# Moving four small waits and reordering the tail of an aligned, gated mixture-of-experts block

### Which function is being tuned?

```python
D = sqrt(max(aa + bb - 2 * small @ large.T, 0))
R[i, j] = D[i, j] + min(R[i-1, j], R[i, j-1], R[i-1, j-1])   # dtw table
# walk back from the end; expanded[j] = sum of small[i] on the path
x = x + tanh(g_xattn) * expanded
X = layernorm(x)
shared = silu(X @ sW1 + sb1) @ sW2 + sb2
activation = sqrt(softplus(X @ routing_W.T + expert_bias))
combine = top-2 of activation, one-hot weighted
routed = sum_e combine[e] * (silu(X @ rW1[e] + rb1[e]) @ rW2[e] + rb2[e])
x = x + tanh(g_ffn) * (shared + routed)
```

### What was edited?

Waits: the second parts of the table's distances (rows 16 on) signal two shared semaphores instead of one each, and all are waited for at step 16. The two GpSimd subtractions of the second bias wait until the last comparison of the table. GpSimd's first low half comes after the gates, not before them. Masks: the transposed products of sequences 2 and 3 are issued before the straight ones of 2 and 3. Normalisers: their spread over partitions is a transpose instead of a matmul. Tail: `normalised(2)` comes after the gates, a seventh first layer is issued ahead of the first second layer, and the shared expert's four additions are made in two of 512 columns.

```diff
-            eng.dma_start(Dall[...], lane_rows[q, :, a:z, :]).then_inc(dall[q][c], 16)
+            eng.dma_start(Dall[...], lane_rows[q, :, a:z, :]).then_inc(tails_in[q % 2] if c else dall[q], 16)
...
             for part in range(2):
+                pool.wait_ge(left_r, NPAIR)
                 pool.wait_ge(b_part, 2 * part + 1)
                 low(b2rest[:, :], b2rest[:, :] if part else b2[:, :], b2part[:, part, :]).then_inc(b_part, 1)
...
+            pool.wait_ge(rt, 2)
             low_halves(0)
-            pool.wait_ge(rt, 2)
             low_halves(1)
             low_halves(2)
...
-            for k in range(B):     # per k: transposed product, then straight product
+            turned_alignment(0)
+            alignment(0)
+            turned_alignment(1)
+            alignment(1)
+            turned_alignment(2)
+            turned_alignment(3)
+            alignment(2)
+            alignment(3)
...
-                    mm = nc.tensor.matmul(pRB[:, S * k:S * k + S], rstd2[:, k:k + 1].to_broadcast([P, P]),
-                                          ident[:, :], start=True, stop=True)
+                    mm = nc.tensor.transpose(pRB[:, S * k:S * k + S], rstd2[:, k:k + 1].to_broadcast([P, P]), ident[:, :])
...
             hidden(HOLD)
+            hidden(HOLD + 1)
             pe.wait_ge(w2l_r, 2)
...
-                if s + HOLD + 1 < NE:
-                    hidden(s + HOLD + 1)
+                if s + HOLD + 2 < NE:
+                    hidden(s + HOLD + 2)
...
-                for q in range(QB):
-                    for c in range(2):
-                        if t == LAG * q + PARTED[c]:
-                            dve.wait_ge(dall[q][c], 16)
+                if t < LAG * QB and t % LAG == 0:
+                    dve.wait_ge(dall[t // LAG], 16)
+                if t == PARTED[1]:
+                    dve.wait_ge(tails_in[0], 16 * QB // 2)
+                    dve.wait_ge(tails_in[1], 16 * QB // 2)
...
-            normalised(2)
             dve.wait_ge(pw, 1)
...
+                    if s == SHARED and k % 2 == 0:
+                        dve.wait_ge(acc_r, B * (s - 1) + k + 2)
+                        both = bass.AP(pY[s][k].tensor, pY[s][k].offset, [list(pY[s][k].ap[0]), [1, 2 * DM]])
+                        nc.vector.scalar_tensor_tensor(out=xt[:, k:k + 2, :].rearrange("p k d -> p (k d)"), in0=both, scalar=outg[:, 1:2],
+                                                       in1=xt[:, k:k + 2, :].rearrange("p k d -> p (k d)"), op0=ALU.mult,
+                                                       op1=ALU.add).then_inc(acc_r, 2)
+                    if s == SHARED:
+                        continue
...
+            normalised(2)
             normalised(3)
             normalised(4)
```

More of the change, by code:

```diff
@@ L222, in build_kernel @@
         c_in = [sem(f"c_in{b}") for b in range(B)]
-        sent, dall, minus_r, xnT2_r = sem("sent"), [[sem(f"dall{q}{c}") for c in range(2)] for q in range(QB)], sem("minus_r"), sem("xnT2_r")
+        sent, dall, tails_in, minus_r, xnT2_r = sem("sent"), [sem(f"dall{q}") for q in range(QB)], [sem("tails_in0"), sem("tails_in1")], sem("minus_r"), sem("xnT2_r")
         w_in, gates_in, small_in, late_in = sem("w_in"), sem("gates_in"), sem("small_in"), sem("late_in")
@@ L311, in receive @@
             a, z = PARTED[c], PARTED[c + 1]
-            eng.dma_start(Dall[q::SIDE, LAG * q + a:LAG * q + z, 1:W + 1], lane_rows[q, :, a:z, :]).then_inc(dall[q][c], 16)
+            eng.dma_start(Dall[q::SIDE, LAG * q + a:LAG * q + z, 1:W + 1], lane_rows[q, :, a:z, :]).then_inc(tails_in[q % 2] if c else dall[q], 16)
         PARTED = (0, 16, HS)
@@ L981, in _, with turned_alignment @@
             pe.wait_ge(tok_ps, KT)
-            for k in range(B):
+            def turned_alignment(k):
                 pe.wait_ge(mask_r, k + 1)
@@ L990, in _, with alignment @@
                         mm.then_inc(turn_ps, 1)
+            def alignment(k):
+                pe.wait_ge(mask_r, k + 1)
                 nc.tensor.matmul(pE[k], mask[:, k, :], cts[:, 0, k, :], start=False, stop=False, skip_group_check=True)
@@ L1416, in gathered @@
                     dve.wait_ge(y_r, B * s + 2 * (k // 2) + 2)
-                    gate_of = outg[:, 1:2] if s == SHARED else gout[:, k, expert[s]:expert[s] + 1]
-                    nc.vector.scalar_tensor_tensor(out=xt[:, k, :], in0=pY[s][k], scalar=gate_of, in1=xt[:, k, :], op0=ALU.mult,
-                                                   op1=ALU.add).then_inc(acc_r, 1)
+                    if s == SHARED and k % 2 == 0:
[6 more added lines that the diff above has]
+                        continue
+                    nc.vector.scalar_tensor_tensor(out=xt[:, k, :], in0=pY[s][k], scalar=gout[:, k, expert[s]:expert[s] + 1],
+                                                   in1=xt[:, k, :], op0=ALU.mult, op1=ALU.add).then_inc(acc_r, 1)
+            normalised(2)
             normalised(3)
```

### What does the profiler show before the change?

How to read it: one execution, slowest core, us unless ns; L and a number is a source line. 1 busy time by engine, 2 the same in 40 slices (tenths; PEclk the granted TensorE clock), 3 DMA queues, 4 the chain that set the end, 5 groups by cost and what they waited for, 6 DMA issues and landing times.

```text
span 104.0 us, 2202 instructions; the slowest of 8 cores (102.9 to 104.0 us)
## 1 busy us (share of the span) xinstructions
PE 79.0 (76%) x581; PEld 57.5 (55%) x581; DVE 89.6 (86%) x558; ACT 64.3 (62%) x126; POOL 44.0 (42%) x90
## 2 busy tenths in 40 slices
PE   3989872339999635796866498768999999999930
PEld 3977862229866423255345396545554666558620
DVE  5569791999999999999999988879689999999880
ACT  0926839699135777329999900025579799999500
POOL 7758909840000006830124089300406488546830
PEclk9999996555899997558999999999999999999996
DMA  2969531879000000000000000000000000000023
GB/s 81 212 175 319 119 53 31 82 155 292 19 3 0 0 3 6 3 0 0 0 0 3 3 12 1 0 0 0 0 6 0 0 0 3 0 0 0 6 81 121
DMA packets 9280, 4.66 MB, mean 45 GB/s; under 512 B 4154, under 2 KB 9220, under 8 KB 9268
## 3 DMA queue, kind: packets, MB, share of 16 engines
q1 hardware_dynamic: 7716, 3.53, 14.8%
q10 hardware_dynamic: 1392, 0.85, 2.7%
q0 software_dynamic: 160, 0.14, 0.8%
HBM read 3.70 MB, written 0.79 MB: 43 GB/s over the span
## 4 chain that ended last, share of the span: by engine, by line
DVE 56%; ACT 12%; PE 11%; DMA 10%; issue 5%; POOL 1%; DVEq 1%; SPq 1%; POOLq 0%
DVE arena L1202 10%; DVE arena L1215 9%; DVE arena L1212 6%; DMA xt<-x 5%; DVE junk L1284 5%; DVE DF L1184 5%; ACT arena L733 4%; DVE LF L1189 4%; ACT Dall L740 4%; ACT turned L743 3%; DMA Dall<-lane_rows 3%; DVE arena L1352 2%; PE bank L1009 2%; DMA lane_rows<-dist 2%; PE bank L1068 1%
## 5 line engine op out<-in xcount | busy, mean ns | idle before, releaser
L1212 DVE TENSOR_TENSOR_SCAN arena<-arena,Dall 128x33 f32<-128x33 f32 x70 | 15.5, 221 | 2.2 <-DMA Dall<-lane_rows 2.2
L901 PE MATMUL bank<-DF,gather 128*128 128x128 f16 x64 | 11.0, 237 | 6.6 <-DVE LF L1189 6.6
L774 PE MATMUL bank<-ident,ones 128*128 128x128 f32 x66 | 11.6, 318 | 3.5 <-POOL ones L363 1.8
L1202 DVE TENSOR_TENSOR arena<-arena 128x32 f32<-128x32 f32 x70 | 13.9, 199 | 0.0
L1068 PE MATMUL bank<-w,Dall 128*128 128x256 f16 x108 | 13.1, 273 | 0.2 <-POOL Dall L415 0.2
L1418 DVE SCALAR_TENSOR_TENSOR xt<-bank,gout,xt 128x256 f32<-128x256 f32 x30 | 12.4, 477 | 0.7 <-PE bank L1068 0.7
L415 POOL TENSOR_TENSOR Dall<-turned,Dall 128x512 f16<-128x512 f32 x9 | 10.5, 1165 | 5.6 <-ACT turned L743 4.0
L1009 PE MATMUL bank<-xT,w 128*128 128x512 f16 x54 | 12.5, 380 | 0.3 <-ACT xT L538 0.3
L901 PEld LDWEIGHTS bank<-DF,gather 128*128 128x128 f16 x64 | 6.8, 107 | 10.7 <-DVE DF L1184 8.6
L774 PEld LDWEIGHTS bank<-ident,ones 128*128 128x128 f32 x66 | 10.3, 225 | 4.0 <-POOL ones L363 1.8
L1068 PEld LDWEIGHTS bank<-w,Dall 128*128 128x128 f16 x108 | 10.0, 98 | 3.3 <-POOL Dall L415 0.9
(11 more groups left out here) (270 smaller groups left out, 208.9 us busy)
## 6 DMA issues: line engine op xcount, KB each, us to landing
w1f<-L_ffn_rW SPq DMA_DIRECT2D x2, 512.0 KB, 7.0
w2f<-L_ffn_rW SPq DMA_DIRECT2D x1, 1024.0 KB, 6.8
xt<-x SPq DMA_DIRECT2D x4, 128.0 KB, 4.4
ct<-ctx ACTq DMA_DIRECT2D x4, 128.0 KB, 4.6
out<-xt SPq DMA_DIRECT2D x2, 128.0 KB, 2.3
out<-xt ACTq DMA_DIRECT2D x2, 128.0 KB, 2.4
lane_rows<-dist SPq DMA_DIRECT2D x3, 64.0 KB, 1.8
w1f<-L_ffn_sW SPq DMA_DIRECT2D x1, 128.0 KB, 5.4
```

Source lines behind the costliest of these rows:

```text
L774: nc.tensor.matmul(o, ones[:, :], ident[:, :], start=True, stop=True)
L901: mm = nc.tensor.matmul(pFlags[:, :, W * q:W * q + W], gather[:, kind, q, lanes_of], flags[:, rows, :], start=(n == 2 and kind == 0), stop ...
L1202: nc.vector.tensor_tensor(M[:, t, 1:W + 1], R[:, t, 1:W + 1], R[:, t, 0:W], ALU.min).then_inc(mrow, 1)
L1212: nc.vector.tensor_tensor_scan(R[:, t + 1, :], M[:, t, :], Dall[:, t, :], BIG, ALU.min, ALU.add).then_inc(costs, 1)
```

### What were the times without the change?

| | |
|---|---|
| time before, median of 3 runs | 106.2 us (106.19 to 106.61) |
| profiled execution: its own time / its span | 105.87 us / 104.0 us |
| DVE busy / PE busy / ACT busy / POOL busy | 86% / 76% / 62% / 42% of the span |
| chain that ended last | DVE 56%, ACT 12%, PE 11%, DMA 10% |
| six first-layer matmuls of one expert (L1009, 380 ns mean, overlapping) | a next group starts 1.3 us after |
| one VectorE step of the sum (L1418) | 477 ns mean, x30 |

### Faster or slower?

Change in run time: +0.74%.

| | before | after |
|---|---|---|
| time, median of 11 runs of each | 106.19 us | 106.94 us |
| ratio after / before, 95% interval | | 1.0074 [1.0047, 1.0100] |
| profiled execution: own time / longest core's span | 105.87 / 104.0 us | 107.24 / 104.5 us |
| spans of the eight cores | 102.9 to 104.0 us | 103.1 to 104.5 us |

The change made the kernel 0.7% slower; it was forecast to be 0.4% faster, and the time lies above the forecast range. In some executions cores of the chip run slower whatever the kernel, and the ratios here leave these out (one of the 11 after, at 108.67 us).

A forecast was written before the change was run, and what follows sets the result against it. VectorE was taken as the limit in the table, with TensorE, ScalarE and VectorE nearly full in the expert pipeline. Terms -0.2 -0.1 +0.15 -0.2 -0.1, and 0.1 partly hidden, gave about -0.4 us: 105.75 us, range 105.1 to 106.5.

The forecast's parts named there:

- Step 1: Table: stretched minimum gone, -0.43 us, about half lost to the next VectorE operation (-0.2 net); two fewer waits, -0.1 us.
- Step 2: Masks: four matmuls, about 0.22 us, now stand ahead of the third straight product; net +0.15 us.
- Step 3: Normalisers: VectorE's 0.22 us wait for the spread goes, as a transpose takes fewer passes; -0.2 us.
- Step 4: Gates and expert pipeline: moved low half and third normalisation, -0.1 us; seventh first layer gives back perhaps 0.1, partly hidden.
- The strongest way to the slower side: Bias subtraction stalls VectorE fully, masks cost 0.2, late eighth and ninth normalisations 0.5 us: 106.9 us; slower overall given 0.12.

### Why was the prediction wrong?

The prediction summed VectorE's and its partners' stages to -0.4 us. The stages do sum to about -0.3 us at full clock. The step that failed is one that the sum did not have: it put TensorE's clock behind the table at nothing, without a reason. This clock was worth more than all the gains together.

**The main cause.** The changed kernel took 106.94 us, against 106.19 before. With six more filler matmuls for TensorE behind the table, which no result needs, it took 105.76 us, 0.9940 [0.9922, 0.9959] of the kernel before, and all eight cores kept the full clock. The same fillers in the kernel before, on another chip, changed nothing (1.0003 [0.9985, 1.0021]). So the whole slowdown hangs on the half clock of the stage behind the table, the walk back, which the change had made more frequent: 7 cores instead of 2 in the profiled executions. On two of them it lasted until about 65.7 us, and VectorE, which had not waited there in the kernel before, waited 1.0 and 1.1 us for the result `V` of a one-column matmul at the end of TensorE's queue. The kernel's time is that of the slowest core, so two cores of eight can set it. But this wait is only the part of the cost that the traces show; by the cores' spans it explains about 0.2 of the 0.75 us (see what stays open).

The section "Part 1: The HAM clock gate" of the page "TensorE: Matmul & The Clock Gate" of the Trainium skill says that a monitor gates the array's clock by how busy TensorE has been recently; the trace agrees, as the granted clock fell to 0.50 on a core where TensorE had been busy for 1.1 of 4 us, and stayed at 1.00 where fillers brought that to 2.2 us.

**Step 1, the table: the gain was right, the price too small.** The forecast was -0.43 us for the stretched minimum, half of it lost again to the next operation, and -0.1 us for two fewer waits. The table became 0.6 us shorter: 0.43 of it the minimum, the rest the waits (with the subtractions' wait taken out of the changed kernel, the table took 36.4 us on the mean of the cores, against 36.6 before). The operation behind it went from 0.42 to 0.77 us, so 0.35 of the 0.43 came back, not 0.2. The larger error is what hung on it: the same 0.35 us lengthened TensorE's idle time from 1.48 to 1.85 us on the slowest core of each. The wait of the two subtractions alone, put into the kernel before, made it 1.0036 [1.0013, 1.0060] times as long, with half clock on seven cores. That is about half of the slowdown. Taken out of the changed kernel, it left 1.0008 [0.9975, 1.0041].

On the stall, the section "Who interferes with whom" of the page "SBUF — State Buffer" of the Trainium skill says that a VectorE instruction with two inputs in SBUF contends with a GpSimd instruction that reads SBUF, and that the later one is blocked until the other has ended. The trace agrees: the operation with two SBUF inputs started 0.18 us behind a subtraction of 0.66 us and took 0.76, while its neighbour with a PSUM input took 0.68 us in both kernels.

**Step 2, the masks: right.** Four matmuls ahead of the third straight product were to cost 0.15 us; from the masks to the variance it became 0.11 us longer on every core.

**Step 3, the normalisers: a little more than forecast.** The copy's wait of 0.22 us was to go. TensorE's four transposes took 0.63 us where eight matmul passes had taken 1.14, and with the tail otherwise as before the stage from the logits to the last sums fell from 25.8 to 25.5 us.

**Step 4, the tail: its worth had the wrong sign.** The forecast was -0.1 us for the gates and 0.1 us, partly hidden, given back for the seventh first layer: together nothing, or a small gain. The gate operation did fall from 1.03 to 0.19 us. But with the new order the stage took 25.68 us, and 25.49 with the old order and the same transposes: +0.19 us. VectorE's waits for the second layers rose from 0.7 to 1.7 us, and the ninth normalisation came late enough for ScalarE's ninth silu to start 0.16 us later behind the copy ahead of it. The prediction had seen most of VectorE's 0.84 us as slack, and the stage, which shrank by only 0.1 us in all, agrees.

**The strongest way to the slower side** was given as 106.9 us. That this is close to the measured time is luck, as it came by another mechanism: it wanted the full stall, the masks and 0.5 us of late normalisations. The stall was there, the late normalisations were worth 0.19 us, and neither explains a kernel that fillers make 1.2 us faster.

**What stays open.** The two waits for `V` lengthen a core by 1 us, but the longest span in the profiled executions rose only from 104.0 to 104.5 us, as these two cores would have been among the shorter ones without it (103.5 and 103.4 us, the longest other one 104.0). Over all 11 executions of the changed kernel the longest span was 104.5 us at the median. In the kernel before, the time less the longest span is always 1.8 to 1.9 us in the experiments, so its 106.19 us stand for a longest span of about 104.3 us (an estimate). That is 0.2 of the 0.75 us. The rest, more than half of the slowdown, lies outside the cores' spans: there the changed kernel has 1.8 to 3.4 us (median 2.5), and 1.75 to 1.84 again with the fillers. No row of the traces shows this part, so how it comes from the same half clock wasn't found. It also needs more than the subtractions' wait. With that wait alone in the kernel before, as many cores had the half clock, but the whole 0.4 us were in the longest span (104.8 us at the median, against 104.4) and the part outside stayed at 1.8 to 1.9 us.

So the parts of the change act together, in a way that is not shown. The old order of the tail, put back into the changed kernel without fillers, gave 1.0022 [0.9992, 1.0053], a larger drop from 1.0074 than the 0.19 us of the tail's stage. Nor is the trigger complete. With the subtractions' wait taken out of the changed kernel, two cores still had the long dip; on both, the second subtraction had stretched a scan behind the table (0.54 and 0.72 instead of 0.41 us). There it started 0.9 and 1.0 us after the first operation behind the table. On the eight cores of the kernel before it started 0.3 to 0.6 us after it and ended ahead of the scan, or 1.4 us after it, when the scan had begun. What moved it wasn't tried.

### What carries over to other kernels?

When an operation is moved out of the way of a critical chain, ask what stands at its new place: here the same stall was paid about 2 us later, and the little delay fell into a stretch in which TensorE was hardly busy. Read the granted clock core by core in such stretches, as a dip that costs nothing on two cores can cost the kernel when it comes more often or lasts longer; a few filler matmuls in the gap are the quick test, and the same fillers in the kernel before are needed to read it, on the same chip if possible. Stages measured at equal clock and the clock itself are two terms of the sum.

### What did the runs show of the hardware?

- TensorE's clock was low for one of two lengths here: about 3 us (0.57 to 0.68 granted from 60 to 64 us on most such cores, no wait on VectorE) and about 7 us (0.50 there, 0.74 to 1.06 us of wait). Both kinds stood side by side on cores of one execution with the same program.
- The length of TensorE's idle time behind the table does not decide alone. All ten cores with the long dip, in four kernels, had 1.6 to 2.1 us of it, but four cores with 1.85 us kept the full clock, and three with 1.2 to 1.4 us had the short dip. With at most 0.74 us, on the 24 cores of the three kernels with more fillers, there was none.
- A 128x256 operation of two SBUF inputs took 0.42 us, and 0.77 beside a GpSimd subtraction of only 9 partitions: so few partitions did not keep it from blocking.
